# GpSimd's gathers held to three slots ahead of TensorE's transposes, and transposes run two k-tiles ahead of products

**Profile.** The page is one execution under the profiler, slowest core; times in us unless marked ns, Lnnn a source line. Parts: engine busy times, 40 slices in busy tenths (PEclk is TensorE's granted clock), DMA queues, the critical chain, the costliest instruction groups (busy, mean ns, idle before and its releaser), DMA issues.

```text
span 632.3 us, 7190 instructions
## 1 busy us (share of the span) xinstructions
PE 573.4 (91%) x1861; PEld 312.2 (49%) x1861; DVE 146.9 (23%) x469; ACT 227.9 (36%) x710; POOL 394.2 (62%) x423
## 2 busy tenths in 40 slices
PE   6999999889878987899779977997799799999998
PEld 1344454335333533354335433543358676888887
DVE  2111130013001211120003001301023204754265
ACT  1223242225222422242225222422244314998565
POOL 5777777777777777777777777777777771000000
PEclk9799979989998999899989999999999999999999
DMA  8952334324332333233423332363233321000000
GB/s 261 346 131 27 27 27 27 27 26 29 27 28 26 27 27 27 27 27 27 27 27 27 27 27 26 27 160 27 27 27 26 28 27 9 1 2 1 0 1 1
DMA packets 18249, 26.77 MB, mean 42 GB/s; under 512 B 7827, under 2 KB 8059, under 8 KB 18236
## 3 DMA queue, kind: packets, MB, share of 16 engines
q0 software_dynamic: 13312, 13.87, 27.2%
q1 hardware_dynamic: 4608, 12.66, 5.8%
q10 hardware_dynamic: 316, 0.07, 0.1%
HBM read 26.56 MB, written 0.02 MB: 42 GB/s over the span
## 4 chain that ended last, share of the span: by engine, by line
POOL 53%; PE 22%; issue 17%; ACT 2%; POOLq 2%; DMA 2%; DVE 2%; SPq 0%; ACTq 0%; DVEq 0%
POOL emb L245 53%; PE bank L805 12%; PE bank L711 3%; PE bank L686 2%; PE bank L735 2%; ACT h L406 2%; DMA emb<-in_table,idx_now 1%; PE bank L761 1%; DMA h<-in_w 1%; PE bank L703 1%; POOLq L238 1%; PE bank L770 1%; DVE h L647 0%; POOLq L239 0%; DVE stats L590 0%
## 5 line engine op out<-in xcount | busy, mean ns | idle before, releaser
L245 POOL DMA_INDIRECT emb<-in_table,idx_now x416 | 393.5, 946 | 129.8 <-issue 123.1
L711 PE MATMUL bank<-w_sb,x_sb 128*128 128x512 f32 x728 | 340.7, 614 | 0.0
L711 PEld LDWEIGHTS bank<-w_sb,x_sb 128*128 128x128 f32 x728 | 136.9, 197 | 143.1 <-issue 143.0
L279 ACT ACTIVATE junk<-emb 128x128 bf16<-128x128 f32 x208 | 64.3, 309 | 216.7 <-DMA emb<-in_table,idx_now 204.4
L480 DVE TENSOR_TENSOR bank<-emb,bank 128x260 f32<-128x260 f32 x91 | 39.4, 433 | 325.5 <-DMA emb<-in_table,idx_now 325.4
L703 PE MATMUL bank<-ident,emb 128*128 128x128 f32 x208 | 43.7, 292 | 46.3 <-DMA emb<-in_table,idx_now 45.0
L703 PEld LDWEIGHTS bank<-ident,emb 128*128 128x128 f32 x208 | 24.3, 141 | 108.9 <-DMA emb<-in_table,idx_now 84.6
L272 ACT ACTIVATE x_sb<-bank 128x256 f32<-128x256 f32 x104 | 38.7, 372 | 106.2 <-PE bank L703 106.2
L805 PE MATMUL bank<-hhi,w2hi 128*128 128x512 f32 x128 | 50.5, 395 | 0.4 <-issue 0.4
L805 PE MATMUL bank<-hhi,w2lo 128*128 128x512 f32 x128 | 50.7, 396 | 0.0
L735 PE MATMUL bank<-x_sb,w_sb 128*128 128x256 f32 x208 | 47.4, 382 | 2.4 <-ACT x_sb L272 2.4
(11 more groups left out here) (85 smaller groups left out, 259.1 us busy)
## 6 DMA issues: line engine op xcount, KB each, us to landing
emb<-in_table,idx_now POOLq DMA_INDIRECT x416, 3.3
w_sb<-in_w SPq DMA_DIRECT2D x13, 512.0 KB, 18.9
h<-in_w SPq DMA_DIRECT2D x6, 512.0 KB, 7.7
w2raw<-in_w SPq DMA_DIRECT2D x8, 256.0 KB, 5.3
h<-in_w SPq DMA_DIRECT2D x1, 256.0 KB, 12.5
idx_all<-in_cat SPq DMA_DIRECT2D x1, 182.0 KB, 3.1
cont_sb<-in_cont_t SPq DMA_DIRECT2D x8, 13.0 KB
diag<-in_cont_diag ACTq DMA_DIRECT2D x1, 45.5 KB, 2.0
```

The lines of the kernel that those rows point to most:

```text
L245: nc.gpsimd.indirect_dma_start(out=emb[:, j, at:at + ROW], out_offset=None, in_=table, in_offset=bass.IndirectOffsetOnAxis(ap=idx_now[:, j ...
L279: nc.scalar.activation(junk[:, :], emb[:, j, k * PAIR + 1:k * PAIR + 1 + P], ACT.Square, accum_out=esq[:, ds(b * BT + j, 1), k]).then_inc( ...
L711: return nc.tensor.matmul(bank[i][:, :], x_sb[:, k, cols], w1_sb[:, k, channels], start=False, stop=stop, skip_group_check=True)
```

**Timings so far.**

| | before |
|---|---|
| time, median of 3 | 633.88 us (633.85 to 635.39) |
| the profiled execution's own time | 634.02 us |
| its span | 632.3 us |
| PE busy | 573.4 us (91%) |
| GpSimd (POOL) busy | 394.2 us (62%) |
| ScalarE (ACT) busy | 227.9 us (36%) |
| VectorE (DVE) busy | 146.9 us (23%) |
| granted TensorE clock, mean | 0.969 |

**Reference program.**

```python
emb_cat = cat_t2[fidx, cat_feats]                       # (2048, 26, 64), a gather
emb_cont = cont_t2[None, :, :] * cont_feats[:, :, None]
E = jnp.concatenate([emb_cat, emb_cont], axis=1)
s = jnp.sum(E, axis=1)
fm_second = 0.5 * jnp.sum(s * s - jnp.sum(E * E, axis=1), axis=1)
deep = E.reshape(E.shape[0], -1)                        # (2048, 2496)
h = jax.nn.relu(_batchnorm(deep @ W1 + b1, g1, be1))    # W1: 2496 x 1024
h = jax.nn.relu(_batchnorm(h @ W2 + b2, g2, be2))       # W2: 1024 x 512
deep_out = (h @ W3 + b3)[:, 0]
out_pos = jax.nn.sigmoid(bias + fm_first + fm_second + deep_out)[:, None]
return jnp.concatenate([1.0 - out_pos, out_pos], axis=1)
```

**Change tried.**

- TensorE runs transposes LEAD = 2 k-tiles ahead of products. A block ends in `finish`: the products of its last two k-tiles bank by bank, and between them the first two transposes of the next block, at banks 1 and 3; then the turns. ScalarE and VectorE treat the first two slots of the next block at the same places.
- In the last block the lead of two is held up to k = 10 (before: one, up to k = 7); then one product, and from k = 11 on products of k - 1 come before the transposes of k.
- GpSimd gathers a slot only when the slot three before it has been transposed (five in block 0), which takes the place of the wait for the same slot of the block before. The first block is unrolled.
- The low and high parts of W2 are made one k-tile later; `idx_all` is longer by one block of zeros.
- Behind each of the first two output parts at the very end stand two products whose result is not used.

```diff
-LAST_CAUGHT_UP = 8
+LEAD = 2
+CAUGHT_UP = 10
+AHEAD = 3
+AHEAD_FIRST = 5
 WARM_PRODUCTS = 7
+BETWEEN = 2
...
-        W2_AT = {k: k - 1 for k in range(1, C1 + 1)}
+        W2_AT = {k: k - LEAD for k in range(LEAD, C1 + LEAD)}
+
+        NEXT_AT = {1: 0, 3: 1}
...
-            with pool.Fori(0, BLOCKS) as b:
+
+            def gather(b, ahead):
+
                 for k in range(KT):
-                    pool.wait_ge(transposed, b * KT + (k + 1))
+                    pool.wait_ge(transposed, b * KT + (KT + k + 1 - ahead))
                     pool.wait_ge(idx_ready, b * KT + (k + 1))
                     pool.wait_ge(summed, b * KT + (k + 1))
                     pool.wait_ge(squared, b * (BT * KT) + BT * (k + 1))
...
+            gather(0, AHEAD_FIRST)
+            with pool.Fori(1, BLOCKS) as b:
+                gather(b, AHEAD)
...
+            for k in range(LEAD):
+                square(0, k)
+                x_copy(0, k)
             with act.Fori(0, BLOCKS - 1) as b:
-                for k in range(KT):
+                for k in range(LEAD, KT):
                     square(b, k)
                     x_copy(b, k)
-                cont_squares(b + 1)
+                    if k == KT // 2:
+                        cont_squares(b + 1)
                 for i in range(ACC_BANKS):
                     stage(b, i)
+                    if i in NEXT_AT:
+                        square(b + 1, NEXT_AT[i])
+                        x_copy(b + 1, NEXT_AT[i])
...
             b = BLOCKS - 1
-            for k in range(KT):
+            for k in range(LEAD, KT):
                 x_copy(b, k)
...
+            def start_block(b, k):
+
+                add_up(b, k)
+                stage_indices(k, (b + 1) * BT)
+                if k == 0:
+                    keep_misc(b)
+
+            for k in range(LEAD):
+                start_block(0, k)
             with dve.Fori(0, BLOCKS - 1) as b:
-                for k in range(KT):
+                for k in range(LEAD, KT):
                     add_up(b, k)
                     stage_indices(k, (b + 1) * BT)
-                    if k == 0:
-                        keep_misc(b)
                 dve.wait_ge(summed, (b + 2) * KT)
                 fm_terms(b, tot)
                 for m in range(ACC_BANKS):
                     stats(b, m)
+                    if m in NEXT_AT:
+                        start_block(b + 1, NEXT_AT[m])
...
             def multiply_tiles(b, k):
                 x_wait(b, k)
                 for i in range(ACC_BANKS):
-                    done = tile_products(k, i, k == KT - 1)
-                    if k == KT - 1:
-                        done.then_inc(sums_full, 1)
+                    tile_products(k, i)
+
+            def finish(b):
+
+                for k in range(KT - LEAD, KT):
+                    x_wait(b, k)
+                for i in range(ACC_BANKS):
+                    for k in range(KT - LEAD, KT):
+                        done = tile_products(k, i, k == KT - 1)
+                    done.then_inc(sums_full, 1)
+                    if i in NEXT_AT:
+                        if NEXT_AT[i] == 0:
+                            misc_products(b + 1)
+                        transpose(b + 1, NEXT_AT[i])
+                for m in range(ACC_BANKS):
+                    turn(b, m)
...
             misc_products(0)
-            transpose(0, 0)
+            for k in range(LEAD):
+                transpose(0, k)
             with pe.Fori(0, BLOCKS - 1) as b:
                 continuous_tiles(b)
-                for k in range(1, KT):
+                for k in range(LEAD, KT):
                     transpose(b, k)
-                    multiply_tiles(b, k - 1)
-                multiply_tiles(b, KT - 1)
-                misc_products(b + 1)
-                transpose(b + 1, 0)
-                for m in range(ACC_BANKS):
-                    turn(b, m)
+                    multiply_tiles(b, k - LEAD)
+                finish(b)
 
 
             b = BLOCKS - 1
             continuous(b)
-            for k in range(1, LAST_CAUGHT_UP):
+            for k in range(LEAD, CAUGHT_UP + 1):
                 transpose(b, k)
-                multiply(b, k - 1)
-            for k in range(LAST_CAUGHT_UP, KT):
+                multiply(b, k - LEAD)
+            for k in range(CAUGHT_UP + 1 - LEAD, CAUGHT_UP):
+                multiply(b, k)
+            for k in range(CAUGHT_UP + 1, KT):
                 multiply(b, k - 1)
                 transpose(b, k)
             multiply(b, KT - 1)
...
-            for _ in range(WARM_PRODUCTS):
-                nc.tensor.matmul(bank[C2 + 1][:, :], w2hi[:, 0, 0:P], hhi[:, 0, :], start=True, stop=True)
+            def keep_warm(times):
+                for _ in range(times):
+                    nc.tensor.matmul(bank[C2 + 1][:, :], w2hi[:, 0, 0:P], hhi[:, 0, :], start=True, stop=True)
+
+            keep_warm(WARM_PRODUCTS)
             m = C2 - 1
             for n in range(ADDED_BY_PE):
                 pe.wait_ge(out2_ready, m * N2 + n + 1)
                 z_parts(m, n, w3[:, m:m + 1], True)
+                keep_warm(BETWEEN)
```

More of the change, by code:

```diff
@@ L85, in build @@
     diag = place("diag", [P, CONT_KT * CONT], f32)
-    idx_all = place("idx_all", [P, TILES * CAT], i32)
+    idx_all = place("idx_all", [P, (TILES + BT) * CAT], i32)
     idx_off = place("idx_off", [P, CAT], i32)
@@ L205, in _ @@
             sp.dma_start(idx_all[:, 0:first], cat[:, 0:first]).then_inc(idx_first, 16)
-            sp.dma_start(idx_all[:, first:], cat[:, first:]).then_inc(idx_in, 16)
+            sp.dma_start(idx_all[:, first:TILES * CAT], cat[:, first:]).then_inc(idx_in, 16)
             rows = w1[CAT * DIM:, :]
@@ L432, in _ @@
             nc.vector.memset(eps[:, :], EPS).then_inc(eps_ready, 1)
+            nc.vector.memset(idx_all[:, TILES * CAT:], 0)
             nc.vector.memset(cont_sb[:, :], 1.0).then_inc(cont_ones, 1)
```

**Forecast.** The prediction took GpSimd's gathers to bound the kernel, a slot of four every 4.99 us. 633.9 plus 5.1 (last block) plus 0.6 (end) gave 639.6 us; it predicted 639.5 us, range 636.5 to 641.5, slower 0.87.

**Outcome.** The edit cost 0.72% of the run time.

| | before | after |
|---|---|---|
| time, median of 10 runs each | 634.03 us (633.41 to 635.39) | 638.44 us (638.05 to 640.0) |
| ratio, 95% interval | | 1.0072 (1.0062 to 1.0082) |
| the profiled execution's own time | 634.02 us | 641.11 us |
| its span | 632.3 us | 639.4 us |
| granted TensorE clock, mean | 0.969 | 0.959 |

The kernel became 4.4 us slower.

What follows compares the result with a forecast made beforehand.

Steps and rivals of the forecast that it cites:

- the order of products and transposes in the last block: Last block: lead of two kept to slot 10 makes product 12 begin 5.1 us later, and the second layer with it.
- The way out that the forecast named: Last block: the two extra products mostly done before slot 10 lands, slot 12 met on landing; time 634.3 us.
- The chain: Behind slot 10: products 8 to 10, transpose 11, product 11, transpose 12 with copies; product 12 begins at 533.4, not 528.25.
- the landing: Last block: slot 10 lands at 517.3, reckoned from 502.28 with three slots of 4.99 us each.
- GpSimd is not held by the limit of three slots: Gathers: a slot's start about 7.5 us after the slot three before landed; TensorE transposes at most some 3 us late.
- The product more that is pending at the block change: Block change: one more product pending (3.53 us), made up after about three slots at 1.1 us each.
- The products between the output parts: Very end: four extra products of about 0.24 us before the closing column products, partly in idle time; +0.6 us.
- The sum: Whole kernel: 633.9 + 5.1 + 0.6 = 639.6 us.

**Why the prediction was right.**

The forecast was 639.5 us, slower; measured were 638.44 us, 4.4 us over before where 5.7 had been summed.

**The main cause is the order of products and transposes in the last block**, and the forecast named it. TensorE runs its program in order. With a lead of two kept up to slot 10, it waits for slots 6 to 10 to land, 5.30 us in all, with two finished operands behind each wait, and when slot 10 is there it still has products 8, 9 and 10 to do. Slot 12 had landed some 4 us before its transpose began at 532.89, by an estimate: its last gather ended at 526.35, and in the kernel before 2.5 us passed from there (524.82) to the transpose (527.34). In the kernel before, TensorE caught up just as slot 12 landed, and the product of k-tile 12, on which the statistics and so the whole second layer hang, began at 528.25; after the change it began at 533.74. The kernel before with nothing but this reordering of the last block took 1.0066 times as long (639.48 against 635.36 us, 4.1 us), of 1.0072 for the whole change. The way out that the forecast named, that the two products of the lead are done before slot 10 lands, is closed by the program: products 8 and 9 stand behind slot 10's transpose, and the trace shows them there, as one group of 48 matmuls with product 10 (518.11, 10.53 us).

**The chain was right, the landing was 0.5 us off.** The forecast had slot 10 land at 517.3 and product 12 follow 16.1 us later. They were 517.84 and 15.90 us, and 517.02 and 15.90 us in the kernel before with only the last block reordered. That the landing fell so near the forecast is partly luck. The forecast counted on an even 4.99 us for a slot, but in the changed kernel the last gather of slot 10 ended 1.5 us later than in the kernel before (516.34 against 514.82), 1.0 us of it by gathers that were stretched in the last block (last section). Against that, TensorE took the slot up 1.50 us after that gather's end, where 2.45 to 2.49 us passed at slots 6 to 9. Why it was sooner is not shown.

**GpSimd is not held by the limit of three slots**: right for the changed kernel. Its idle time was 129.7 us against 129.8, and with the limit taken out the ratio was 1.0070 and the last gather ended at the same time within 0.01 us. A trap for the reader lies here. In the table of waits of the changed kernel the gathers are put down to TensorE 22 times:

```profile
POOL emb L253 <- issue: 112.2, 368, 0.3
POOL emb L253 <- PE bank L730: 6.7, 22, 0.3
POOL emb L253 <- ACT junk L291: 5.8, 19, 0.3
```

But the longest of each is 0.3 us, which is what every gather waits, named or not. A semaphore that arrived last within an idle time that would have been there anyway has cost nothing.

**The product more that is pending at the block change** was judged to be made up within about three slots, at no price. It is made up, but it has a price of its own. With the last block's order, GpSimd's wait and the end put back together, so that the lead of two up to the last block change was left and little else, the kernel took 1.0021 times as long (635.13 against 634.06 us, 1.1 us). TensorE enters product 0 of the last block 3.4 us later (479.83 against 476.45) and then has no idle time left there. In the one trace of it, a product mostly at the lower clock, 5.14 instead of 3.6 us, showed as 0.56 us at product 12; the other 0.83 us of that execution came from the closing products at a granted clock of 0.67, so that the 1.1 us of the medians is only in part explained. It does not seem to add to the main cause, since with the order of the change TensorE has 5.30 us of idle time in which to make such delays up: the order alone gave 1.0066, and order and lead together, without the extra products at the end, 1.0060. The intervals, some 0.0014 to either side, would hide a small sum.

**The products between the output parts** were put at 0.6 us, and cost 0.64 us from the second layer's first product to the closing ones: 96.31 against 95.67 us, and of five variants the two with them took 96.30 and 96.32 us there, the three without 95.68 us each.

**The sum** came out 1.3 us above the measured difference of medians, and 1.4 us below the difference of the two profiled executions. The latter is told by product 12, 0.4 us later than forecast (533.74 against 533.4), and by closing products at a low granted clock (0.97 us). The former stays partly open. Even with the reordering alone the trace has product 12 later by 4.67 us, and the medians differ by 4.1 us. A reading that fits, and was not tested, is that the kernel before has no slack either: slot 12 was transposed at 527.34, with the product ahead of it only just done, so that delays in other executions of it reach the end, while the changed order takes them up in its idle time.

**Taking the order back returned less than adding it cost.** The changed kernel with only the last block's order put back still took 1.0045 (four executions, 635.5 to 639.6 us), so the order is worth 4.1 us on top of the kernel before and only 1.7 us in the changed one. The lead at the block changes accounts for 0.0021 of the 1.0045 and the extra products for 0.0010. The other 0.0014, some 0.9 us, is about as large as the uncertainty of a ratio of four executions, and stays open. One candidate is the limit of three slots, which was taken out by itself only while the order of the change was in place. With the old order product 0 stands ahead of the transposes of slot 2, and these came at 484.81 in the execution whose product 0 ran at the lower clock, after GpSimd had begun the first gather of slot 5 at 484.42. With the limit on, that gather would have waited for them, by an estimate some 0.8 us (484.81 + 0.38 - 484.42). With the order of the change the transposes of slot 2 came at 480.33, ahead of product 0, and the limit could not bite. No run put the limit alone beside the old order.

**What to carry to other kernels.**

Running transposes ahead of products buys cover for the copy between them (0.47 us of waiting a slot here), and is paid at the end of the stream, where every product of lead stands behind the last landings. A lead of one covered the copy already: in the kernel before, the product behind slot 7's transpose at 502.28 began at 502.55 without a wait, so the second k-tile of lead had nothing left to save there. Where the supply and not TensorE sets the pace, write down for the last few slots when each lands and what is still to be done then; give the lead up so early that only one product is left behind the last landing. In an engine that works in order, idle time in front of a transpose is lost if ready products stand behind it.

**What the runs showed of the hardware.**

Apart from the first few of a run, nearly every gather of GpSimd takes 0.94 to 0.95 us, but one takes up to 1.45 us when it starts while VectorE is in one of the eight subtractions that split W2 (two operands in SBUF, 128x512, 0.69 us). Timeline of GpSimd and VectorE in the changed kernel:

```profile
508.40 0.95 POOL L253 DMA_INDIRECT emb<-in_table,idx_now  x1 [0.31 <-issue]
509.45 0.69 DVE L568 TENSOR_TENSOR w2lo<-w2raw,w2hi 128x512 fp32r<-128x512 f32 x1 [3.55 <-ACT w2hi L346]
509.65 1.32 POOL L253 DMA_INDIRECT emb<-in_table,idx_now  x1 [0.30 <-issue]
...
513.77 0.95 POOL L253 DMA_INDIRECT emb<-in_table,idx_now  x1 [0.30 <-issue]
514.83 0.69 DVE L568 TENSOR_TENSOR w2lo<-w2raw,w2hi 128x512 fp32r<-128x512 f32 x1 [4.68 <-ACT w2hi L346]
515.02 1.32 POOL L253 DMA_INDIRECT emb<-in_table,idx_now  x1 [0.30 <-issue]
```

The earlier in the subtraction it starts, the longer it is: started 0.07 us in it took 1.45 us (changed kernel without the extra products), 0.20 us in 1.32 us, 0.33 us in 1.18 us (the one with the last block's order put back), and over 0.6 us in the usual 0.94 to 0.95 us. One that had begun before the subtraction was not stretched; nor were two that began 0.02 and 0.04 us into it (0.94 us each), and there the subtraction took 0.74 and 0.75 us instead of 0.69 (kernel with the lead up to the last block change alone). That is a wait for the rest of the subtraction, not a slower pace: in the traces of all seven kernels the last block has 18 gathers of 1.0 us or more, and every one of them ended 0.81 to 0.83 us after the subtraction in which it started. The Trainium skill, "Trainium Architecture — The Big Picture", section "What this means for kernel authors", says that the port pair that VectorE and GpSimd share is an exclusive lock and not a split of bandwidth, and its "GPSIMD Engine Reference", section "Specifications", names VectorE instructions with two SBUF inputs as a case of contention; these rows agree with both, as far as a gather waits for a subtraction. The other way round hardly anything was lost: subtractions that began while a gather was under way took 0.69 to 0.71 us, and none took more than 0.75 us. The kernel before had one such meeting late in the run (a gather of 1.36 us at 478.46); the change moved the subtractions by a k-tile and had four, with 1.4 us over the usual in all against 0.4 us. That is 1.0 of the 1.5 us by which the last gather ended later (526.35 against 524.82). The other 0.5 us was there when the last block's gathers began (460.19 against 459.72), ahead of every subtraction, and its cause is not shown. Slot 10's last gather was late by the same two parts; in the traces the meetings came and went with where the subtractions happened to fall.
